# Loops in place of straight code, and one-element memsets on VectorE, in a four-layer graph network

**Profiler page.** The page is one execution under the profiler, slowest core; times in us unless marked ns, Lnnn a source line. Parts: engine busy times, 40 slices in busy tenths (PEclk is TensorE's granted clock), DMA queues, the critical chain, the costliest instruction groups (busy, mean ns, idle before and its releaser), DMA issues.

```text
span 874.0 us, 12467 instructions
## 1 busy us (share of the span) xinstructions
PE 780.0 (89%) x3852; PEld 603.8 (69%) x3852; DVE 661.1 (76%) x1629; ACT 592.3 (68%) x1225; POOL 244.3 (28%) x737
## 2 busy tenths in 40 slices
PE   5999998999999999996689999989896957999986
PEld 4788887767779998875556666656665325777775
DVE  5888865888778777777779999976776565787773
ACT  4455554986776666654489999985664745877873
POOL 5645510000000000011745454325673013323320
PEclk9999999999999999999579999999999887999999
DMA  7400000000000000000000000001000000010101
GB/s 220 143 1 1 1 1 1 0 1 1 0 1 1 1 1 1 1 1 0 0 1 1 1 1 1 1 1 49 1 1 0 0 1 0 25 37 26 37 25 48
DMA packets 21466, 13.91 MB, mean 16 GB/s; under 512 B 749, under 2 KB 19866, under 8 KB 21402
## 3 DMA queue, kind: packets, MB, share of 16 engines
q1 hardware_dynamic: 21402, 13.13, 5.1%
HBM read 8.94 MB, written 4.19 MB: 15 GB/s over the span
## 4 chain that ended last, share of the span: by engine, by line
PE 59%; ACT 15%; DVE 14%; issue 6%; POOL 4%; DMA 1%; DVEq 0%; ACTq 0%; SPq 0%; POOLq 0%
PE bank L293 12%; PE bank L295 11%; PE bank L294 11%; PE bank L679 10%; ACT scratch_f L891 7%; PE bank L509 6%; PE bank L768 3%; PE bank L685 3%; DVE scratch_f L1248 3%; ACT scratch_f L900 2%; ACT scratch_f L1047 1%; ACT scratch_f L286 1%; PE bank L722 1%; DVE ln_stats L249 1%; PE bank L726 1%
## 5 line engine op out<-in xcount | busy, mean ns | idle before, releaser
L891 ACT ACTIVATE scratch_f<-bank,lstm_bias 128x512 f32<-128x512 f32 (+1 forms) x252 | 146.3, 638 | 21.4 <-DVE scratch_f L1248 13.8
L509 PE MATMUL bank<-ident,scratch_f 128*128 128x128 f32 x720 | 109.6, 289 | 39.5 <-ACT scratch_f L1047 15.9
L286 ACT ACTIVATE scratch_f<-x_stream,ln_bias,ln_rstd 128x128 f32<-128x128 f32 x256 | 104.9, 482 | 50.4 <-POOL ln_bias L278 50.2
L509 PEld LDWEIGHTS bank<-ident,scratch_f 128*128 128x128 f32 x720 | 85.5, 147 | 64.1 <-issue 16.8
L479 POOL TENSOR_TENSOR scratch_f<-col_hi,col_lo 128x512 f32<-128x512 f32 x16 | 34.6, 2166 | 316.5 <-DVE col_lo L1264 292.3
L679 PE MATMUL bank<-scratch_f 128*128 128x512 f32 (+3 forms) x256 | 95.0, 514 | 3.5 <-DVE scratch_f L1297 3.5
L293 PE MATMUL bank<-col_hi,scratch_r 128*128 128x512 f32 (+1 forms) x252 | 93.7, 372 | 4.3 <-ACT scratch_f L891 2.8
L293 PE MATMUL bank<-scratch_r 128*128 128x512 f32 (+4 forms) x224 | 84.9, 379 | 10.7 <-DVE state_lo L1264 7.5
L295 PE MATMUL bank<-col_hi,scratch_r 128*128 128x512 f32 (+1 forms) x252 | 92.8, 368 | 0.0
L294 PE MATMUL bank<-col_lo,scratch_r 128*128 128x512 f32 (+1 forms) x252 | 92.5, 367 | 0.0
L293 PE MATMUL bank<-adjT_hi,scratch_r 128*128 128x512 f32 x192 | 79.7, 415 | 8.4 <-DVE scratch_r L1400 6.2
(11 more groups left out here) (185 smaller groups left out, 1815.4 us busy)
## 6 DMA issues: line engine op xcount, KB each, us to landing
x_stream<-in_x SPq DMA_DIRECT2D x16, 256.0 KB, 5.2
out_x<-x_stream SPq DMA_DIRECT2D x16, 256.0 KB, 2.3
adj_rows<-in_adj SPq DMA_DIRECT2D x2, 1024.0 KB, 6.4
scratch_f<-in_L_gnn_Whh SPq DMA_DIRECT2D x1, 768.0 KB, 8.2
scratch_f<-in_L_gnn_W SPq DMA_DIRECT2D x2, 128.0 KB, 2.6
scratch_f<-in_L_gnn_Wqkv SPq DMA_DIRECT2D x1, 192.0 KB, 2.8
scratch_f<-in_L_gnn_Wg SPq DMA_DIRECT2D x2, 64.0 KB, 5.9
gat_w<-in_L_gnn_W SPq DMA_DIRECT2D x1, 64.0 KB, 1.8
```

The source lines that it names most:

```text
L286: i = act.activation(N[:, st.ring(lag, ring), c, :], X[:, bass.ds(b, 1), c, :].rearrange("p o d -> p (o d)"), ACT.Relu, bias=nbias[:, r, c ...
L509: mm = pe.transpose(bank[bk][:, i * P:(i + 1) * P], s, ident[:, :])
L891: i = act.activation(tile_view(TG[:, k, g, :], p), tile_view(bank[4 * k + g], p), ACT.Tanh, bias=lstm_bias[:, p - 1, g:g + 1], scale=1.0 i ...
```

**Old kernel.**

- time, median of 3 runs: 875.89 us (875.07 to 876.32)
- the profiled execution: 875.89 us, span 874.0 us
- PE busy: 780.0 us, 89%
- DVE busy: 661.1 us, 76%
- ACT busy: 592.3 us, 68%
- POOL busy: 244.3 us, 28%
- instructions: 12467
- granted TensorE clock, mean: 0.966

**Task.**

```python
for layer in (L0, L1, L2, L3):
    h = jnp.maximum(_layernorm(x, axis=-1), 0.0)
    x = x + layer(h, adj)
# L0: two graph convolutions  h = relu(adj @ (h @ Wg + bg)), then for p = 1..4 an LSTM over
#     windows of p nodes; its last hidden state replaces node i*p + p-1
# L1: graph attention: softmax_j(leaky_relu(s1_i + s2_j) masked by adj) @ (h @ W)
# L2: A_hat @ h, linear 128->256, batch norm, ReLU, linear 256->128, batch norm
#     (A_hat is adj + I scaled by the inverse roots of the degrees)
# L3: causal attention with adj added to the scores, then @ Wo
```

**Patch.**

`pipeline` keeps the first `start` steps and the last ones as straight code and puts the steps between them into a hardware loop (`Fori`) whose body holds `unroll` steps. The LSTM stages loop over all pairs of units but the first and the last, and SyncE loops over the 16 stores. Inside a loop batch numbers are register values, so addresses along the batch and the values of waits are computed by the engine. Apart from that, `apart` writes one zero with a VectorE memset ahead of some statistics and table-reduce instructions.

```diff
 def pipeline(eng, start, unroll, lags, step, between=lambda j: None, first=0):
-    for j in range(first, NB + lags):
+    for j in range(first, start):
+        step(Step(j, j))
+        between(j)
+    with eng.Fori(0, (NB - start) // unroll) as i:
+        for k in range(unroll):
+            step(Step(i * unroll + (start + k), start + k, i, unroll))
+    for j in range(NB, NB + lags):
         step(Step(j, j))
         between(j)
...
+        pad = sb("pad", [1, 32])
...
+        pads = []
+        def apart(dve):
+            pads.append(len(pads) % 32)
+            dve.memset(pad[0:1, pads[-1]:pads[-1] + 1], 0.0)
         def ln_stats(dve, st, lag, nth):
...
+            apart(dve)
             for c in range(CH):
                 i = dve.bn_stats(stats[:, r, c, :], ...)
...
             for p in range(1, SKIP + 1):
                 R_ = lstm_units(p)[2]
                 after = (p + 1, 0) if 1 < p < SKIP else None
-                for r in range(R_ - 1):
-                    body(p, r, (p, r + 1) if p > 1 else None)
+                body(p, 0, (p, 1) if p > 1 else None)
+                if R_ > 2:
+                    with eng.Fori(1, R_ - 1) as r:
+                        body(p, r, (p, r + 1) if p > 1 else None)
                 body(p, R_ - 1, after)
...
-            for b in range(NB):
+            with sp.Fori(0, NB) as b:
                 sp.wait_ge(att["final"], b + 1)
                 sp.dma_start(ov[:, bass.ds(b, 1), :, :], X[:, bass.ds(b, 1), :, :]).then_inc(out_dma, 16)
...
                 if st.has(2):                       # gat_step
+                    apart(dve)
                     u_row(2)
                     v_row(1)
...
                 if st.has(2):
+                    apart(dve)
                     u_row(3)
                     v_row(2)
...
                     dve.wait_ge(l2_zkept, b + 1)    # l2_step
+                    apart(dve)
                     for h in range(HALVES):
...
                 dve.wait_ge(l2_o, b + 1)            # l2b_step
+                apart(dve)
                 dve.bn_stats(bst2[:, bass.ds(b, 1), :].rearrange("p o s -> p (o s)"),
...
+                    apart(dve)                      # att_step, u_row
                     dve.tensor_tensor_reduce(U[:, r, c, 0:w], bank[3 + c % 2][:, 0:w], A[:, c, 0:w], 1.0, NEG,
```

**Forecast.** It took DVE, PE and ACT as nearly full, with little slack to hide additions on DVE; 875.9 us plus 6 for memsets and 13 for loops gave 895 us, 8 in 10 between 879 and 925.

**After the run.** Run time went up by 0.97%.

The kernel became slower: 884.69 us (883.23 to 884.84, 4 runs) against 876.0 us (875.07 to 876.32, 4 runs), ratio 1.0097, 95% interval 1.0080 to 1.0114. The profiled execution took 884.98 us, its span is 883.3 us.

What follows compares the result with a forecast made beforehand.

Steps and rivals of the forecast that it cites:

- The term for the memsets: 192 one-element memsets on DVE, at 83 ns each 16 us of DVE work, of which 6 us were put on the path.
- a busy engine lets such a delay through: Graph attention: its 48 memsets (4 us) fall on DVE with 12% idle and should mostly show.
- The last attention, as forecast, hid its memsets: Last stage: its 80 memsets fall on DVE, a third idle there, and should mostly hide.
- The term for the loops: About half of every pipeline becomes a loop: 28 passes on PE at an estimated 0.45 us, 13 us in all.
- shows after a wait that ends late: In loops, most branch and register work runs ahead; the rest shows after late-ending waits, on all engines in turn.
- Counting on PE: The loops' cost was counted over PE's 28 passes, at 0.45 us a pass.
- The rival, faster by spared code loading: Loops spare a third of 52 us of "issue": 17 us off, 865 us with memsets; faster by over 0.2%: chance 0.07.
- The other danger: Every backward branch has to fetch its code again, and the time passes 920 us; no chance of its own given.

**Why the prediction was right in direction and too high.**

It forecast 895 us (879 to 925) and slower; the kernel took 884.69 us. The direction and the range held, the size did not: 8.7 us were lost where 19 were forecast, 6 of them for the memsets and 13 for the loops. Both terms were too large. The memsets cost nothing measurable and the loops about 6 us; the rest of the loss is the clock, for which there was no term.

**Main cause.** About 6 us were lost to register work inside the looped steps: addresses and wait values that were constants are computed by the sequencer, between the release of a wait and the instruction behind it, on the engines that a stage's cycle runs through. In the profiled executions the looped stages grew by 6.4 us together, of which 0.3 us is also there with the memsets alone. In L2's second linear map a register operation of 60 ns on ACT carries the wait ahead of each pair of activations, and the cycle of two batches there grew from 3.60 to 3.77 us: 3.70 with loops on ACT alone, 3.67 with loops on PE alone, 3.59 on DVE alone. LSTM p = 1 grew by 0.50 us, and by 0.54 with loops on ACT alone and 0.00 on DVE alone; p = 3 by 0.77, 0.10 and 0.81. In the last attention the looped steps of the changed kernel start about 8.6 us apart (two of them 8.96 and 8.71), against a steady 8.47 before (+1.57 us over the looped part), while the straight steps at its end keep their old period (+0.01 us). With the loops of all stages but the LSTMs and the stores gone the kernel took 879.55 us against 877.57. That the register work is the reason is read from where it lies in the traces and from which engine's loops bring each loss; no run has the loops without it.

**No single engine carries it.** Loops on PE alone took 877.78 us against 876.99, on ACT alone 878.63 against 877.57, on DVE alone with the memsets 879.41 against 877.57; but with PE straight and the others looped it was 883.17 against 876.99, and with DVE straight and no memsets 882.21. In the traces the losses do add up in most stages: over LSTM p = 1 to 3, the settled part of graph attention and the second linear map of L2 they are 0.6 us with PE's loops, 1.5 with ACT's and 2.0 with DVE's and the memsets, and 4.0 with all. In the last attention they don't: it grew by 0.08 us with PE's loops, shrank by 0.06 with ACT's, grew by 0.53 with DVE's, and by 1.57 with all. It grew by 0.94 with PE straight and by 0.06 with DVE straight, so DVE's loops are needed for that loss. That slack on one engine takes up a delay on it alone, and not delays on all three, is an explanation that no run isolates.

**The term for the memsets** was 6 us: 192 at 83 ns, in part hidden. Alone they moved the time from 876.99 to 877.38 us, within the noise (ratio 0.9996, 0.9977 to 1.0016). The step that failed is the price of one, taken from an accumulator read of 83 ns. A memset's record is 59 ns long, 11.3 us for all, but with the memsets alone each lay inside the record of another DVE instruction and made what followed start 13 to 21 ns later; DVE's busy time rose by 1.8 us. Graph attention grew by 0.85 us with its 48 memsets, where 4 were expected. That a busy engine lets such a delay through held: the settled part grew by 0.63 us, about 20 ns for each of its memsets. The last attention, as forecast, hid its memsets, and all of them.

**The term for the loops** was 13 us, 0.45 us a pass over PE's 28 passes, an estimate for which no row gave a price. This step failed too: the loops cost about 6 us. The unit was wrong: the cost is by step and by wait, not by pass. With the same steps in 2 passes instead of 6, LSTM p = 1 lost 0.54 us (0.50 in 6 passes) and L2's second linear map 1.24 us (1.16). Both stages together lost 1.7 us where 12 passes at 0.45 us would be 5.4. That the work "shows after a wait that ends late" was right, and is what the idle times ahead of ACT's instructions show. Counting on PE was wrong too: with loops on PE alone the kernel took 877.78 us against 876.99, no difference that can be measured, and of the three engines PE's loops added least.

**The rival, faster by spared code loading,** didn't come. The instruction queues moved 52 packets instead of 64, and nothing got faster that can be tied to it. The other danger, more than 920 us from code fetched again at each branch, didn't come either. The Trainium skill says in "Runtime: NRT & Kernel Launch", under "Instruction fetch mechanics", that a taken branch whose target isn't in the engine's window of two pages forces a fetch before execution goes on. The traces don't contradict it: the looped kernel loaded less code, and going from five branches back to one saved nothing in either stage, which fits bodies short enough to stay in reach. It isn't shown for every loop: in the last attention DVE waits twice, for 0.36 and 0.12 us, once in each pass, and the cause stays open.

**The clock** was not in the forecast and is the second part of the loss. In the profiled executions TensorE ran at half clock for 58.7 us before and 74.3 us changed. The stretch at the entry of graph attention was 23.9 and 30.7 us long, and the entry grew by 2.76 us. LSTM p = 4, which has no loop, had none before and 3.4 us changed, and grew by 1.69 us. The memsets alone, and the kernel looped only in the LSTMs, had 23.9 us at the entry; the changed kernel and the six other variants looped in the later stages had 30.7 us. The stretch in p = 4 came with the changed kernel, with DVE's loops alone, with the kernel looped only in the LSTMs and with the one of fewer branches, and not with PE or DVE straight. How loops whose first pass in graph attention comes some 35 us later lengthen the one, and what brings the other, isn't settled. They are not theirs alone: in 19 runs of the kernel before on one chip the mean clock was between 0.961 and 0.966, and the three runs at 0.966 took 874.75 to 875.37 us, the four at 0.961 876.8 to 880.89 us. At one clock, 0.966, two executions of the kernel with fewer branches took 881.31 and 881.98 us, and two of before on the same chip 875.09 and 875.8. So about 6 us are lost with the mean clock alike, and 2 to 3 us of the first measurement, in which four of the five changed executions had 0.962 and the profiled one of before 0.966, are, by estimate, the clock's.

**What to carry to other kernels.**

Turning straight code into a loop costs by what is computed in registers between a wait and its instruction, on the engines of the stage's cycle, and in the two places tested not by the branch; so price it by waits and dynamic addresses in a step, and look at the idle time ahead of the instruction that closes the cycle. A run with one engine changed doesn't say what all changed together do: run both "this one alone" and "all but this one", and compare them stage by stage in the traces, where tenths of a microsecond show that the whole time hides. Don't price a small added instruction by the length of its record; look at how much later the next one starts. Before a whole is split among causes, look at the granted clock, as its stretches shift with small changes upstream and are as large as the effects sought.

**What the runs showed that was not expected.**

- A one-element memset takes 59 ns on DVE, but what follows it starts only 13 to 21 ns later. 192 of them, 11.3 us by their records, raised DVE's busy time by 1.8 us and left the kernel's time where it was (ratio 0.9996).
- By the medians the loops on PE, ACT and DVE alone cost 0.8, 1.1 and 1.8 us, of which only the last is clear of noise, and the whole change cost 8.7 us. By the traces the stages ahead of the last attention add up (0.6, 1.5 and 2.0 us against 4.0); what doesn't is the last attention and the clock.
- A hardware loop of one pass is folded by the compiler to constants: 109 register operations on PE instead of 361.
- A register operation can carry the wait. In the changed kernel's trace of L2's second linear map one of 32 ns on PE waits for the activations, and the weight load comes 85 ns after its start; before, the load itself waited.
- The changed kernel and all eight of the experiments, the one with memsets alone included, go through the last graph convolutions about 0.9 us faster than the profiled execution of before, and the changed kernel is 2.5 us ahead of it after the first 157 us, before it has lost anything. So a difference of 1 us between two single traces can be chance.
